# Attention scores in 32x128 TensorE tiles, probabilities turned in 32x32 blocks by VectorE

### What is the reference?

```python
# block 0
h = adaln(x, c)                                  # RMS norm, then scale and shift from the condition
attn = einsum('bhnd,bhmd->bhnm', q, k) * 8**-0.5
attn = where(mask == 0, -inf, attn); attn = where(all_inf, 0, attn)
x = x + softmax(attn) @ v @ proj_w.T + proj_b
x = x + (silu(x1) * x2) @ w2.T + b2              # x1, x2 from adaln(x, c) @ w1.T + b1
# block 1
nx = ln(x) * (1 + sc_m) + sh_m
o1..o4 = mha(nx, ..., bias)                      # four attentions: distance, band, pair and no bias
gate = softmax(concat(o1..o4) @ fus_wg + fus_bg)
x = x + g_m * ((gate0*o1 + gate1*o2 + gate2*o3 + gate3*o4) @ fus_wo)
x = x + g_f * ((silu(ln2 @ w1) * (ln2 @ w3)) @ w2)   # ln2 = ln(x) * (1 + sc_f) + sh_f
```

### What was edited?

For scores the queries, not the keys, are now copied and masked by slot, and a matmul over 32 rows has 4 slots x 32 queries as its stationary operand (32x128) and 32 keys as its moving operand. Probabilities then lie with slot and query on the partitions and keys along the row, so that a transpose of 32x32 blocks gives the layout that the product with the values needs. VectorE does it in one instruction for 128x512, from SBUF to SBUF; the TensorE transposes and the ScalarE copies behind them are gone. The mask of block 0 is added for all keys by one product with an identity, and the stages that counted attended keys are gone. The products of the norms (`n_xn_`, `z_xn_`, `a_xn_`, `f_xn_`) move from GpSimd to VectorE. The first load of constants is split in three and reordered. The lists of all engines are in a new order, with short runs of matmuls on ones (`warm`) at many places of TensorE's list; before there was only one, at the start.

```diff
-        z_qs, z_ks = three("z_qs", [P, P]), three("z_ks", [P, J, P])
+        z_qs, z_ks = three("z_qs", [P, SEQS, J, S]), three("z_ks", [P, P])
-        a_qs, a_ks = two("a_qs", [P, M, P]), two("a_ks", [P, J, M, P])
+        a_qs, a_ks = two("a_qs", [P, M, SEQS, J, S]), two("a_ks", [P, M, P])
@@ z_score
-                    mm(bank(first + r * step)[:, 0:P], same_b16[:, :], mask16[:, t, :].unsqueeze(1).to_broadcast([P, J, S]),
+                    mm(bank(first + r * step)[:, 0:P], mask16[:, t:t + 1].to_broadcast([P, P]), ident16[:, :],
...
-                        last = mm(bank(first + r * step)[tok, 0:P], z_qs[t % 3][row, tok], z_ks[t % 3][row, :, tok],
+                        last = mm(bank(first + r * step)[:, tok], z_qs[t % 3][row, q, :, :], z_ks[t % 3][row, tok],
@@ a_score
-                            last = mm(bank(of[r])[tok, m * P:m * P + P], a_qs[t % 2][row, m, tok], a_ks[t % 2][row, :, m, tok],
+                            last = mm(bank(of[r])[:, m * P + q * S:m * P + q * S + S], a_qs[t % 2][row, m, q, :, :], a_ks[t % 2][row, m, tok],
@@ TensorE
-            def a_turn(r, t, b):
-                made(pe, a_exp_ok[r], t)
-                for m in range(M):
-                    last = pe.transpose(bank(b)[:, m * P:m * P + P], a_p[t % 2][:, r, m, :, :], ident)
-                last.then_inc(a_turned[r], 1)
             def a_weigh(r, t, b):
-                made(pe, a_pt_ok[r], t)
+                made(pe, a_turned[r], t)
@@ ScalarE
-            def a_pt_(r, t, b):
-                made(act, a_turned[r], t)
-                act.copy(a_pt[t % 2][:, r, :, :].rearrange("p m t -> p (m t)"), bank(b)).then_inc(a_pt_ok[r], 1)
             def a_k(t, b):
-                for s in range(J):
-                    last = act.activation(a_ks[t % 2][:, s, :, :].rearrange("p m t -> p (m t)"), bank(b), ACT.Copy, scale=slot[:, s:s + 1])
+                act.copy(a_ks[t % 2][:, :, :].rearrange("p m t -> p (m t)"), bank(b)).then_inc(a_k_ok, 1)
             def a_q(t, b):
-                act.activation(a_qs[t % 2][:, :, :].rearrange("p m t -> p (m t)"), bank(b), ACT.Copy, scale=SCALE).then_inc(a_q_ok, 1)
+                for j in range(J):
+                    last = act.activation(a_qs[t % 2][:, :, :, j, :].rearrange("p m b q -> p (m b) q"), bank(b).rearrange("p (x q) -> p x q", q=S),
+                                          ACT.Copy, scale=slot_s[:, j:j + 1])
@@ VectorE (z_turn is the same on a tile of block 0)
+            def a_turn(r, t):
+                made(dve, a_exp_ok[r], t)
+                dve.transpose(a_pt[t % 2][:, r, :, :].rearrange("p m t -> p (m t)"), a_p[t % 2][:, r, :, :, :].rearrange("p m b k -> p (m b k)"))\
+                    .then_inc(a_turned[r], 1)
+            def z_xn_(t):
+                made(dve, z_rn_ok, t)
+                ts(z_xn[t % 2][:, :], x1[t % 2][:, :], z_rn[t % 2][:, 0:1], None, ALU.mult).then_inc(z_xn_ok, 1)
+            def a_xn_(t):
+                made(dve, a_rs_ok, t)
+                ts(a_xn[t % 2][:, :], x2[t % 2][:, :], a_mv[t % 2][:, 0:1], a_rs[t % 2][:, 0:1], ALU.subtract, ALU.mult).then_inc(a_xn_ok, 1)
...
@@ SyncE
+            sp.dma_start(cond_sb[:, :], cond).then_inc(in_["cond"], 16)
             sp.dma_start(x_in[:, 0, :], x[0:P, :]).then_inc(in_["x"], 16)
-            sp.dma_start(cond_sb[:, :], cond).then_inc(in_["cond"], 16)
+            load_early(slice(0, first), "ident")
+            load_early(slice(last, columns(EARLY)[1]), "mod_w")
+            load_early(slice(first, last), "early")
             sp.dma_start(mask_raw[:, :], mask).then_inc(in_["mask"], 16)
-            load("early", early)
```

More of the change, by code:

```diff
@@ L555, in _ @@
-            pe.wait_ge(wo_ok, 1)
-            pe.wait_ge(wo_ok, 2)
+            s_turnc(0)
+            s_mods(1)
+            n_turn(0, 2)
+            warm(5, 3)
+            z_qkv(0, 3)
+            warm(8, 4)
+            z_score(0, 4, 1)
+            pe.wait_ge(cond_ok, 1)
+            warm(1, 0)
+            n_turn(1, 0)
+            pe.wait_ge(mod0_ok, 2)
+            warm(3, 1)
+            z_qkv(1, 1)
+            pe.wait_ge(n_xs_ok, 1)
+            s_ada(2)
+            pe.wait_ge(z_v_ok, 1)
@@ L579, in _ @@
+            s_wo(0, 1)
+            pe.wait_ge(z_x1_ok, 1)
+            s_wo(1, 0)
+            pe.wait_ge(n_xs_ok, 3)
+            z_qkv(4, 3)
+            pe.wait_ge(z_q_ok, 4)
+            z_weigh(1, 2)
+            pe.wait_ge(wo_ok, 1)
+            z_qkv(5, 1)
+            pe.wait_ge(wo_ok, 2)
+            z_tx(0, 0)
             pe.wait_ge(z_sub_ok, 3)
             z_score(3, 4, 1)
-            z_proj(1, 3)
+            pe.wait_ge(z_xs_ok, 1)
+            z_up1(0, 0)
+            z_to(1, 2)
@@ new lines, in _ @@
+            z_to(3, 2)
+            pe.wait_ge(z_k_ok, 7)
+            z_qkv(7, 0)
+            z_proj(2, 1)
+            z_proj(3, 2)
+            pe.wait_ge(z_x2_ok, 1)
+            pe.wait_ge(z_sub_ok, 5)
+            z_score(5, 3, 1)
+            z_tx(1, 7)
+            pe.wait_ge(z_x1_ok, 3)
+            s_wo(2, 1)
+            pe.wait_ge(z_x1_ok, 4)
+            a_tx(0, 2)
+            pe.wait_ge(z_q_ok, 8)
+            s_wo(3, 0)
+            pe.wait_ge(z_xs_ok, 2)
+            z_up1(1, 7)
@@ new lines, in _ @@
+            z_proj(4, 5)
+            pe.wait_ge(z_h1_ok, 12)
+            a_kp(1, 6)
+            pe.wait_ge(a_sub_ok[1], 1)
+            z_up1(3, 1)
+            pe.wait_ge(a_sub_ok[2], 1)
+            z_up2(2, 2)
+            z_to(5, 3)
+            pe.wait_ge(a_q_ok, 2)
+            z_up2(3, 4)
+            pe.wait_ge(a_sub_ok[0], 1)
+            pe.wait_ge(z_x1_ok, 5)
+            pe.wait_ge(a_k_ok, 2)
+            pe.wait_ge(a_sub_ok[3], 1)
+            a_score(1, 0, 5, 6, 7)
+            pe.wait_ge(z_h1_ok, 16)
@@ new lines, in _ @@
+            a_vp(1, 1)
+            pe.wait_ge(z_g_ok, 3)
+            a_weigh(2, 0, 2)
+            z_proj(5, 3)
+            a_weigh(3, 0, 2)
+            pe.wait_ge(a_v_ok, 2)
+            a_weigh(0, 0, 1)
+            a_weigh(1, 0, 1)
+            pe.wait_ge(a_sub_ok[0], 2)
+            z_down(2, 0)
+            pe.wait_ge(a_o_ok[1], 1)
+            a_to(0, 2)
+            pe.wait_ge(a_o_ok[0], 1)
+            pe.wait_ge(a_ot_ok, 1)
+            warm(3, 1)
+            a_proj(0, 1, 2)
+            pe.wait_ge(a_sub_ok[3], 2)
@@ new lines, in _ @@
+            warm(14, 7)
+            z_down(3, 7)
+            pe.wait_ge(a_f_ok, 4)
+            pe.wait_ge(z_x1_ok, 6)
+            pe.wait_ge(z_g_ok, 4)
+            z_score(6, 1, 1)
+            pe.wait_ge(a_sub_ok[1], 2)
+            a_weigh(0, 1, 5)
+            pe.wait_ge(a_sub_ok[2], 2)
+            a_weigh(2, 1, 6)
+            a_weigh(1, 1, 5)
+            a_weigh(3, 1, 6)
+            pe.wait_ge(z_x2_ok, 3)
+            a_tx(2, 0)
+            pe.wait_ge(a_o_ok[0], 2)
+            f_tx(0, 5)
@@ new lines, in _ @@
+            pe.wait_ge(a_o_ok[1], 2)
+            a_to(1, 6)
+            pe.wait_ge(a_xs_ok, 3)
+            a_vp(2, 0)
+            pe.wait_ge(f_xs_ok, 1)
+            pe.wait_ge(a_ot_ok, 2)
+            a_proj(1, 5, 6)
+            pe.wait_ge(a_v_ok, 3)
+            f_up1(0, 0)
+            pe.wait_ge(z_sub_ok, 7)
+            a_qp(2, 1)
+            z_tx(4, 2)
+            a_kp(2, 3)
+            z_tx(5, 4)
+            pe.wait_ge(a_f_ok, 8)
+            z_weigh(6, 5)
+            f_up3(0, 6)
@@ new lines, in _ @@
+            a_kp(3, 7)
+            pe.wait_ge(a_sub_ok[0], 3)
+            f_up1(1, 0)
+            pe.wait_ge(a_q_ok, 4)
+            z_up2(4, 2)
+            pe.wait_ge(z_h1_ok, 24)
+            pe.wait_ge(a_sub_ok[2], 3)
+            pe.wait_ge(f_y_ok, 1)
+            pe.wait_ge(a_k_ok, 4)
+            a_score(3, 1, 3, 4, 7)
+            pe.wait_ge(f_v_ok, 2)
+            a_vp(3, 0)
+            pe.wait_ge(z_g_ok, 5)
+            a_weigh(2, 2, 2)
+            pe.wait_ge(f_g_ok, 2)
+            a_weigh(0, 2, 6)
@@ new lines, in _ @@
+            a_weigh(3, 2, 2)
+            a_weigh(1, 2, 6)
+            pe.wait_ge(a_v_ok, 4)
+            f_down(1, 0)
+            z_proj(6, 5)
+            pe.wait_ge(a_sub_ok[3], 4)
+            z_down(4, 7)
+            pe.wait_ge(a_sub_ok[0], 4)
+            z_up2(5, 1)
+            pe.wait_ge(a_o_ok[0], 3)
+            a_to(2, 6)
+            pe.wait_ge(a_o_ok[1], 3)
+            pe.wait_ge(a_sub_ok[1], 4)
+            warm(5, 2)
+            a_proj(2, 2, 3)
+            pe.wait_ge(f_y_ok, 2)
@@ new lines, in _ @@
+            a_weigh(0, 3, 0)
+            pe.wait_ge(a_ot_ok, 3)
+            a_weigh(2, 3, 6)
+            a_weigh(3, 3, 6)
+            a_weigh(1, 3, 0)
+            pe.wait_ge(a_f_ok, 12)
+            pe.wait_ge(a_sub_ok[2], 4)
+            pe.wait_ge(z_x1_ok, 7)
+            warm(3, 2)
+            z_score(7, 2, 1)
+            pe.wait_ge(a_o_ok[0], 4)
+            warm(2, 0)
+            a_to(3, 0)
+            pe.wait_ge(a_o_ok[1], 4)
+            pe.wait_ge(z_x2_ok, 5)
+            warm(2, 6)
@@ new lines, in _ @@
```

(395 more changed lines are left out.)

1241 lines of the change are left out of this document (362 added, 879 removed).

### What does the profiler show before the change?

One profiled execution on the slowest core, in us unless ns is written; L12 is line 12 of the kernel. 1 busy time (PEld: TensorE's weight loads), 2 busy tenths in 40 slices (PEclk: granted clock), 3 DMA queues, 4 the chain that ended last, 5 costly groups with the idle time before them and its releaser, 6 DMA issues.

```text
span 214.2 us, 9369 instructions
## 1 busy us (share of the span) xinstructions
PE 181.3 (85%) x4043; PEld 155.4 (73%) x4043; DVE 144.4 (67%) x432; ACT 118.6 (55%) x299; POOL 47.2 (22%) x77
## 2 busy tenths in 40 slices
PE   7438996899999996699999699999997979976383
PEld 7327875779786885588977588878986957864372
DVE  4524153575794879968469878768988839747743
ACT  7422566978396753374927538098633718861020
POOL 4290030061502003340110252200035410000400
PEclk9755699999999999999999969999999999999678
DMA  4990065001220000021100000202000020200000
GB/s 129 299 411 30 19 149 92 13 16 28 58 58 3 6 0 3 5 58 34 28 17 15 3 0 5 60 4 72 1 18 0 0 70 5 61 15 3 0 0 24
DMA packets 7656, 9.72 MB, mean 45 GB/s; under 512 B 1536, under 2 KB 5696, under 8 KB 7616
## 3 DMA queue, kind: packets, MB, share of 16 engines
q1 hardware_dynamic: 7616, 9.13, 15.1%
HBM read 5.62 MB, written 0.56 MB: 29 GB/s over the span
## 4 chain that ended last, share of the span: by engine, by line
PE 60%; DVE 22%; issue 9%; ACT 8%; POOL 1%; DVEq 0%; ACTq 0%; POOLq 0%
PE bank L409 19%; PE bank L469 7%; PE bank L414 5%; PE bank L476 4%; PE bank L485 4%; PE bank L452 3%; PE bank L463 3%; DVE a_top L1166 3%; DVE a_p L1171 3%; DVE z_g L1143 2%; PE bank L382 2%; PE bank L501 2%; DVE a_f L1207 2%; ACT z_h L1594 2%; PE bank L375 1%
## 5 line engine op out<-in xcount | busy, mean ns | idle before, releaser
L1166 DVE TENSOR_REDUCE a_top<-bank 128x16 f32<-128x512 f32 x32 | 20.8, 682 | 11.1 <-PE bank L469 11.0
L1623 ACT COPY a_pt<-bank 128x512 f32<-128x512 f32 x32 | 18.6, 597 | 10.9 <-PE bank L476 10.8
L1603 ACT ACTIVATE a_ks<-bank,slot 128x512 f32<-128x512 f32 x32 | 19.4, 696 | 7.4 <-PE bank L409 7.4
L1619 ACT ACTIVATE a_p<-a_p 128x512 f32<-128x512 f32 x32 | 20.3, 652 | 2.1 <-DVE a_p L1171 2.1
L1171 DVE TENSOR_TENSOR a_p<-bank,a_top 128x512 f32<-128x512 f32 x32 | 20.8, 672 | 0.0
L409 PE MATMUL bank<-f_h,w_ffn 128*128 128x128 f32 x128 | 19.3, 305 | 1.6 <-DVE f_h L1066 1.6
L409 PE MATMUL bank<-z_hm,w_mlp 128*128 128x128 f32 x128 | 17.9, 283 | 2.4 <-issue 1.2
L409 PEld LDWEIGHTS bank<-f_h,w_ffn 128*128 128x128 f32 x128 | 17.7, 218 | 2.4 <-issue 2.2
L476 PE MATMUL bank<-w_early,a_p 128*128 128x128 f32 x128 | 19.0, 279 | 0.0
L409 PEld LDWEIGHTS bank<-z_hm,w_mlp 128*128 128x128 f32 x128 | 15.6, 192 | 3.2 <-issue 2.0
L409 PE MATMUL bank<-a_h,w_qkv 128*128 128x128 f32 x128 | 17.2, 281 | 0.0
(11 more groups left out here) (154 smaller groups left out, 388.6 us busy)
## 6 DMA issues: line engine op xcount, KB each, us to landing
a_vs<-a_v SPq DMA_DIRECT2D x32, 72.0 KB, 2.3
gates<-gate_dram SPq DMA_DIRECT2D x4, 256.0 KB, 5.1
w_mlp<-in_mlp SPq DMA_DIRECT2D x1, 772.0 KB, 8.0
w_qkv<-in_qkv SPq DMA_DIRECT2D x1, 768.0 KB, 10.7
w_ffn<-in_ffn SPq DMA_DIRECT2D x1, 768.0 KB, 12.3
w_ada<-in_ada SPq DMA_DIRECT2D x1, 717.0 KB, 9.3
z_vs<-z_v SPq DMA_DIRECT2D x32, 18.0 KB, 2.7
out_x<-x SPq DMA_DIRECT2D x8, 64.0 KB, 1.5
```

What stands on the lines that cost most here:

```text
L1166: dve.tensor_reduce(a_top[t % 2][:, r, :], s, AX_X, ALU.max).then_inc(a_top_ok[r], 1)
L1603: last = act.activation(a_ks[t % 2][:, s, :, :].rearrange("p m t -> p (m t)"), bank(b), ACT.Copy, scale=slot[:, s:s + 1])
L1619: act.activation(p, p, ACT.Exp).then_inc(a_exp_ok[r], 1)
L1623: act.copy(a_pt[t % 2][:, r, :, :].rearrange("p m t -> p (m t)"), bank(b)).then_inc(a_pt_ok[r], 1)
```

### What were the times without the change?

| | value |
|---|---|
| median of three runs | 218.13 us |
| the profiled execution's own time | 216.11 us |
| its span in the profile | 214.2 us |
| TensorE (PE) busy | 181.3 us, 85% |
| TensorE weight loads (PEld) busy | 155.4 us, 73% |
| VectorE (DVE) busy | 144.4 us, 67% |
| ScalarE (ACT) busy | 118.6 us, 55% |
| GpSimd (POOL) busy | 47.2 us, 22% |
| chain that ended last | PE 60%, DVE 22%, issue 9%, ACT 8% |

### What was predicted before the run?

TensorE was taken to hold the kernel between 40 and 200 us before the change, VectorE after it. 214 + 1 - 6 gave a span of 209 to 211, with 2 us above it 212 us; 8 times in 10 between 202 and 228.

### Did it help?

The kernel now needs 6.4% more time.

The changed kernel takes 232.52 us, the median of four runs (231.87 to 233.96), against 218.77 us for the kernel before in the runs of the same comparison. The ratio is 1.0637, with a 95% interval of 1.0549 to 1.0725: slower by 6.4%. Some executions of a kernel run at a lower granted clock and some per cent longer than its others: ratios here are taken without them, medians over all runs.

What follows compares the result with a forecast made beforehand.

Steps and rivals of the forecast that it cites:

- if loads into the four row groups overlap, they stay near 15.6 us: Block 1's score matmuls on TensorE: moving side 128 to 32 columns, stationary 32 to 128, time unchanged near 15.6 us.
- TensorE's foretold loss of up to 24 us: TensorE without its transposes, 19.0 us in block 1 and some 4.8 in block 0, loses about 24 us.
- the rival: Score loads into different row groups do not overlap: 38 ns on 1280 loads, 49 us more, about 240 us; no separate chance.
- part of which the warm matmuls fill again: On TensorE, matmuls on ones take up part of the about 24 us saved; the part is not sized.
- the bottleneck moves from one engine to the other: Middle stretch: from TensorE to in-order VectorE, which at some 95% busy needs about 161 us where it took 160.
- the ends: Start without mask count and GpSimd's products, each softmax with one hop between engines less: some 4 to 6 us saved together.

### Why was the prediction wrong?

**The main cause.** The change made the kernel slower because each of the 1280 score matmuls now loads 128 stationary columns instead of 32. With the score matmuls alone put back to 32 stationary and 128 moving columns (narrow scores), the changed kernel took 213.82 us instead of 232.52; by the ratios that is 2.7% under the kernel before (1.8 to 3.6) instead of 6.4% over it. The new shape alone, put into the kernel before, took it from 217.44 to 241.59 us. Both ways the scores' TensorE time changes by some 21 us (15.6 and 4.3 us with 32 columns, 30.2 and 10.4 with 128).

The shapes differ in one thing more: the narrow matmuls go to 16 tiles of 32x32 in the array, the wide ones to four of 32x128. No run took this apart from the length of the loads. But four tiles are not slow by themselves: in the kernel before, the product with the values goes to four tiles of 128x32, with loads of 32 columns and 36 moving columns, and takes 14.4 ns for each (14.7 / 1024).

```profile
L485 PE MATMUL bank<-a_vs,a_pt 128*32 128x36 f32 x1024 | 14.7, 200 | 2.0 <-issue 2.0
```

**The step that failed** was the term for block 1's score matmuls in TensorE's sum, "if loads into the four row groups overlap, they stay near 15.6 us". The condition was true and the conclusion was not: they took 30.2 us. The loads do overlap: with the same matmuls in an order that stays in one row group for four matmuls, the kernel took 322.59 us, and at full clock a block of 32 scores took 78 ns a matmul instead of 34. But with four loads of 128 columns overlapped, a load and its matmul still take 29.5 ns (30.2 / 1024), where a pair of the narrow shape takes 15.2 (15.6 / 1024). Whatever the moving side, cut to a quarter, gave back, the load side took it and 14 ns a matmul more. With the matmuls on ones this turned TensorE's foretold loss of up to 24 us into a gain of 27.

The Trainium skill, TensorE: Matmul & The Clock Gate, section LDWEIGHTS (loading the stationary operand), prices a load by its columns alone, columns / 1.2 ns, so that 32x128 costs what 128x128 does: an estimate of 107 ns for 128 columns. The trace agrees on the rows' part, with load records of 187 ns for 32x128 and a median of 192 for the 128x128 matmuls on ones. The records themselves are longer than the page's figure, but from 32 to 128 columns they grow by 85 ns (102 to 187), beside 80 by the page. An estimate from it, 107 / 4 for four groups, is 27 ns, near the 29.5 measured. TensorEngine Tiling (Array Packing) of the Trainium skill, section Key Properties, says that tiles load and multiply in parallel; the run with the other order (78 against 34 ns) agrees.

**The price was read from the wrong row.** For the rival the prediction took 38 ns more for a load of 128 columns, the transposes' 141 ns against the scores' 103. Loads of ordinary float32 matmuls with 128 columns stood in the same view of the kernel before, most of them at 191 to 218 ns:

```profile
L409 PEld LDWEIGHTS bank<-a_h,w_qkv 128*128 128x128 f32 x128 | 15.3, 191 | 1.3 <-issue 1.2
```

Against 103 that is 88 or more, and the changed kernel's own load took 187. A transpose's load is no stand-in for a matmul's. With 85 ns in place of 38 the rival's own sum would have come to about 300 us.

**The rival** was that loads into different row groups do not overlap, with 240 us. Its time is nearer the measured 232.52 than the forecast of 212, but that is luck, from a price too low on a mechanism that the runs refute: in the order that makes loads of one row group follow one another, block 1's score matmuls took 97.6 us (part of it at half the clock), not 30.2.

**The clock was left out.** The prediction counted on TensorE's being relieved of 24 us, "part of which the warm matmuls fill again". The matmuls on ones took 25.7 us more than before, all of it, and they paid for themselves: with all but the 18 at the start taken out, the changed kernel took 244.74 us (240.24 to 249.19), and with narrow scores 227.41 instead of 213.82. Without them TensorE's granted clock was lower, 0.839 to 0.878 instead of 0.919 in the changed kernel, 0.854 to 0.908 instead of 0.959 to 0.984 with narrow scores. The wide scores go with dips of their own: in the changed kernel the clock fell to its lower level for some 3.5 us six times after 60 us, five of them within 1.2 us of the end of a block of scores, without a gap in TensorE's records. At half the clock a dip of 3.5 us does 1.7 us of work less, so six are, by estimate, at most some 10 us; the kernel before had one such dip and one of some 7 us, which makes 5. No run isolates this cost, and the mean clock does not set the time by itself: executions of the kernel before with 0.961 to 0.965 took 217.5 to 218.5 us, those with 0.917 to 0.929 in the same comparison 216.5 to 217.4.

**VectorE was sized well and judged wrongly.** Its turns took 0.69 us (0.67 foretold) and its total 174.7 us (176 foretold); its part in the middle stretch came to 143.7 us, not 153, as more of it fell into the first 40. But "the bottleneck moves from one engine to the other" does not hold. In the changed kernel the chain of waits has TensorE at 69% and VectorE at 18%. With narrow scores and no turns in block 1 VectorE was busy for 18 us less, and the time went from 213.82 to 212.59 us, with ratios of 0.9731 and 0.9748 to the kernel before. So it is luck, and bears out no argument for VectorE, that the kernel with narrow scores comes near the forecast 212.

**Where the hoped-for gain went.** Even with narrow scores, 24.5 us of transposes and 23 us of ScalarE copies less bring only 2.7%, some 6 us. The profiles (spans of 214.2 and 208.2 us) place them: the first score of block 1 starts at 49.5 us instead of 54.7, and from the first to the last it is 127.8 us instead of 128.2. The start gained 5 us, the size foretold for the ends, and the middle nothing. How much of the 5 is the clock's is open: the mean clock of the first 40 us was 0.91 in this execution and 0.79 in the other, and in the changed kernel, also with 0.79, the first score came at 56.8 us. In the middle the matmuls on ones took the transposes' place, and 18 us of VectorE work could leave without effect. What holds that stretch is not settled; in the whole kernel's chain of waits TensorE has 49%, VectorE 27%, and issue 13%. The order of the lists, the norm products on VectorE, the new mask product and the split load were not tried alone.

### What carries over to other kernels?

When the stationary and the moving side of a small matmul are exchanged, price both: for each row group count its loads and their stationary columns, and read the price from loads of the same kind and type, not from those of transposes. Here the shape with the shorter side stationary was the cheaper one, and changing the row group from one matmul to the next was worth a factor of two and more. TensorE time that is saved may be no gain by itself; look at the granted clock after the saving. And before calling an engine that is busy for 83% the bottleneck, take part of its work out once and measure.

### What did the runs show of the hardware?

- The same float32 matmuls with 32x128 stationary and 32 moving columns, in blocks of 32 at full clock, took 34 ns each with a new row group at every matmul and 78 ns with four in a row in one group. In blocks of 128 it was 29.5 ns, and 95 with the clock falling to half on the way.
- The granted clock fell to 1.2 GHz within 1.2 us behind five of eight blocks of 128 such matmuls, without a gap in TensorE's records. With the blocks as 32x32 tiles with 128 moving columns the one profiled execution of the otherwise same kernel had no dip after 60 us; with VectorE's turns out as well there were two.
- A VectorE turn of 128x512 float32 in 32x32 blocks, SBUF to SBUF, took 0.69 us, about what its subtraction from PSUM took (0.67).
- With 178 more matmuls on ones, 25.7 us of TensorE time, the changed kernel was 8 to 12 us faster than without them (232.52 us against 240.24 for the shortest and 244.74 for the median), at a mean granted clock of 0.919 instead of 0.839 to 0.878.
